# Attention and routed feed-forward on one core: the normalisation of tokens and context goes from VectorE to ScalarE, with new orders of all engines

## The edit

The layer normalisation of tokens and context of a batch is done by ScalarE as `x * rstd + nb`, with `nb = -mean * rstd` from one VectorE instruction, where VectorE did `(x - mean) * rstd`. TensorE gets `keep_warm(n)`, n products of a zero tile into the output bank, at places before and in the first three passes. Two transfers change places: the last part of the first context goes over ScalarE's queue, the four broadcast rows go over SyncE's behind the mask. All engines' orders are new; PE, DVE and ACT steps start at another place of the loop. `first_pass` to `third_pass` and the unrolled last steps are reordered in the same manner and left out below.

```diff
@@ sync
-            load(0)
+            sp.dma_start(x_all[:, 0:TT, :], x_t[:, 0:TT, :]).then_inc(batch_in[0], 16)
+            sp.dma_start(c_in[0][:, :, 0:DC], c_t[:, 0:TT, :]).then_inc(batch_in[0], 16)
             ...
+            sp.dma_start(row_b[:, :, :], rows.rearrange("(o r) d -> o r d", o=1).broadcast_to([P, 4, D])
+                         ).then_inc(rows_in, 16)
@@ tensor
+            def keep_warm(n):
+                for _ in range(n):
+                    pe.matmul(o_bank[:, 0:N], maskb[0][:, 0:P], maskb[0][:, 0:N], start=True, stop=True)
             def first_pass():
                 lat_transposes(0)
                 ctx_transposes(0)
+                keep_warm(4)
             ...
             def second_pass():
                 ...
+                keep_warm(6)
                 ...
                 q_transposes(0)
+                keep_warm(2)
                 k_transposes(0, 0)
+                keep_warm(3)
                 k_transposes(0, 1)
             def third_pass():
                 ...
+                keep_warm(5)
                 q_transposes(1)
             def step(t):
+                project_qk(t + 1, 1)
+                weighted_values(t - 1, 1)
+                scores(t, 4)
+                scores(t, 6)
+                project_ctx(t + 1, 0)
+                project_ctx(t + 1, 1)
+                prob_transposes(t, 0)
+                prob_transposes(t, 1)
+                out_projection(t - 1, kind_bank["y"])
                 project_v(t + 1)
-                prob_transposes(t, 0)
-                project_ctx(t + 1, 1)
-                out_projection(t - 1, kind_bank["y"])
-                prob_transposes(t, 1)
                 prob_transposes(t, 2)
+                prob_transposes(t, 3)
+                q_transposes(t + 1)
+                prob_transposes(t, 4)
+                ctx_transposes(t + 2)
                 lat_transposes(t + 2)
-                ctx_transposes(t + 2)
-                prob_transposes(t, 3)
-                prob_transposes(t, 4)
-                q_transposes(t + 1)
+                weighted_values(t, 0)
                 prob_transposes(t, 5)
-                weighted_values(t, 0)
                 ...
                 project_qk(t + 2, 0)
-                project_qk(t + 2, 1)
-                scores(t + 1, 4)
-                scores(t + 1, 6)
-                weighted_values(t, 1)
-                project_ctx(t + 2, 0)
+            pe.wait_ge(setup_p, 2)
             pe.wait_ge(vecs_in, 16)
+            keep_warm(5)
+            pe.wait_ge(mv_ready, 1)
+            keep_warm(5)
@@ vector
-            def normalise(b):
-                p = b % 2
+            def mean_products(b):
                 dve.wait_ge(rstd_ready, b + 1)
                 if b:
-                    dve.wait_ge(ps["cT"], b)
-                for j in range(TT):
-                    dve.tensor_scalar(ln[:, j, :], x_all[:, TT * b + j, :],
-                                      mv[:, j, 0:1], rstd[:, j:j + 1], ALU.subtract, ALU.mult)
-                    last = dve.tensor_scalar(cn[:, j, :], c_in[p][:, j, :],
-                                             mv[:, TT + j, 0:1], rstd[:, TT + j:TT + j + 1], ALU.subtract, ALU.mult)
-                last.then_inc(ln_ready, 1)
+                    dve.wait_ge(ln_ready, b)
+                dve.scalar_tensor_tensor(nb[:, :], mv[:, :, 0:1].rearrange("p t o -> p (t o)"), -1.0, rstd[:, :],
+                                         ALU.mult, ALU.mult).then_inc(nb_ready, 1)
@@ scalar
-            act.dma_start(row_b[:, :, :], rows.rearrange("(o r) d -> o r d", o=1).broadcast_to([P, 4, D])
-                          ).then_inc(rows_in, 16)
+            act.dma_start(c_in[0][:, :, DC:DC + DH], c_t[:, 0:TT, P:DC]).then_inc(batch_in[0], 16)
+            def normalise(b):
+                p = b % 2
+                act.wait_ge(nb_ready, b + 1)
+                if b:
+                    act.wait_ge(ps["lnT"], b)
+                    act.wait_ge(ps["cT"], b)
+                for j in range(TT):
+                    act.activation(ln[:, j, :], x_all[:, TT * b + j, :], ACT.Identity,
+                                   bias=nb[:, j:j + 1], scale=rstd[:, j:j + 1])
+                    last = act.activation(cn[:, j, :], c_in[p][:, j, :], ACT.Identity,
+                                          bias=nb[:, TT + j:TT + j + 1], scale=rstd[:, TT + j:TT + j + 1])
+                last.then_inc(ln_ready, 1)
             def step(t):
-                latent_values(t + 1)
-                copy_probT(t, 0)
+                exponentials(t, 4)
                 kv_out(t + 1, 0)
+                exponentials(t, 5)
                 kv_out(t + 1, 1)
                 exponentials(t, 6)
-                exponentials(t, 7)
+                copy_probT(t, 0)
+                normalise(t + 2)
+                latent_values(t + 1)
                 copy_probT(t, 1)
                 copy_probT(t, 3)
+                exponentials(t, 7)
                 ...
@@ gpsimd
             def inverse_std(b):
                 pool.wait_ge(mv_ready, b + 1)
+                if b:
+                    pool.wait_ge(ln_ready, b)
             def step(t):
-                ctx_low(t + 1)
                 scale_prob(t, 0)
                 scale_prob(t, 1)
+                ctx_low(t + 1)
                 ...
-                add_bo(t)
+                add_bo(t + 2)
```

More of the change, by code:

```diff
@@ L98, in build @@
         rstd = sb("rstd", [P, 4])
+        nb = sb("nb", [P, 4])
         ln = sb("ln", [P, TT, D])
@@ L178, in build @@
         mv_ready, rstd_ready, ln_ready, small_v = sem("mv_ready"), sem("rstd_ready"), sem("ln_ready"), sem("small_v")
+        nb_ready = sem("nb_ready")
         pool_step = sem("pool_step")
@@ L494, in first_pass, with second_pass @@
                 ctx_transposes(0)
+                keep_warm(4)
                 pe.wait_ge(wlat_lo_s, 1)
                 project_qk(0, 0)
+            def second_pass():
                 project_qk(0, 1)
@@ L499, in first_pass, with third_pass @@
                 project_ctx(0, 0)
-            def second_pass():
+                project_ctx(0, 1)
                 project_v(0)
-                project_ctx(0, 1)
+                keep_warm(6)
+                lat_transposes(1)
                 ctx_transposes(1)
-                lat_transposes(1)
                 q_transposes(0)
+                keep_warm(2)
                 k_transposes(0, 0)
+                keep_warm(3)
                 k_transposes(0, 1)
                 scores(0, 0)
+                scores(0, 2)
                 project_qk(1, 0)
+            def third_pass():
                 project_qk(1, 1)
-                scores(0, 2)
                 scores(0, 4)
                 scores(0, 6)
+                project_v(1)
                 project_ctx(1, 0)
-            def third_pass():
+                project_ctx(1, 1)
                 prob_transposes(0, 0)
+                lat_transposes(2)
                 prob_transposes(0, 1)
-                project_ctx(1, 1)
                 prob_transposes(0, 2)
+                ctx_transposes(2)
                 prob_transposes(0, 3)
[L523 to L526, removed]
+                keep_warm(5)
                 q_transposes(1)
                 weighted_values(0, 0)
+                prob_transposes(0, 4)
+                k_transposes(1, 0)
                 prob_transposes(0, 5)
-                k_transposes(1, 0)
+                prob_transposes(0, 6)
                 k_transposes(1, 1)
-                prob_transposes(0, 6)
                 prob_transposes(0, 7)
@@ L536, in third_pass @@
                 project_qk(2, 0)
[L537 to L541, removed]
-            def step(t):
+            def step(t):
+                project_qk(t + 1, 1)
[7 more added lines that the diff above has]
+                out_projection(t - 1, kind_bank["y"])
                 project_v(t + 1)
-                prob_transposes(t, 0)
-                project_ctx(t + 1, 1)
-                out_projection(t - 1, kind_bank["y"])
-                prob_transposes(t, 1)
                 prob_transposes(t, 2)
+                prob_transposes(t, 3)
+                q_transposes(t + 1)
+                prob_transposes(t, 4)
+                ctx_transposes(t + 2)
                 lat_transposes(t + 2)
-                ctx_transposes(t + 2)
-                prob_transposes(t, 3)
-                prob_transposes(t, 4)
-                q_transposes(t + 1)
+                weighted_values(t, 0)
                 prob_transposes(t, 5)
-                weighted_values(t, 0)
                 k_transposes(t + 1, 0)
@@ L576, in _ @@
                 step(t)
+            project_qk(B - 1, 1)
+            weighted_values(B - 3, 1)
+            scores(B - 2, 4)
+            scores(B - 2, 6)
+            project_ctx(B - 1, 0)
+            project_ctx(B - 1, 1)
+            prob_transposes(B - 2, 0)
+            prob_transposes(B - 2, 1)
+            out_projection(B - 3, kind_bank["y"])
             project_v(B - 1)
```

(177 more changed lines are left out.)

## The program it belongs to

```python
# x: 16 x 256 x 256 (batches, tokens, width), ctx: 16 x 256 x 192, float32
def xattn(ctx, latents, mask, ...):
    xn = layernorm(ctx, ln_x_g, ln_x_b)
    ln = layernorm(latents, ln_l_g, ln_l_b)
    q = ln @ Wq.T
    kv = concatenate([xn @ Wkv.T, ln @ Wlkv.T], axis=1)   # 512 keys
    k, v = kv[..., :256], kv[..., 256:]                   # 4 heads of 64
    attn = einsum(rmsnorm(q) * SCALE, rmsnorm(k))
    attn = softmax(where(mask, attn, -max))
    return (attn @ v) @ Wo.T + bo

x = x + xattn(ctx, layernorm(x), mask, ...)
# light FFN on all tokens; heavy FFN added for tokens picked by a top-k
x = x + ffn(layernorm(x), ...)
```

## Where the time went without the edit

| what | value |
|---|---|
| median of three runs | 611.55 us |
| profiled execution: its own time | 610.67 us |
| profiled execution: span | 608.5 us |
| busy PE, DVE, ACT, POOL over the span | 563.6, 493.9, 386.0, 327.3 us |
| PE busy from 410 to 500 us (feed-forward) | 89.54 of 90.00 us |
| chain that ended last, by engine | PE 54%, DVE 29%, ACT 6%, POOL 6% |

### Its profile

One profiled execution on the slowest core, in us unless ns is written; L12 is line 12 of the kernel. 1 busy time (PEld: TensorE's weight loads), 2 busy tenths in 40 slices (PEclk: granted clock), 3 DMA queues, 4 the chain that ended last, 5 costly groups with the idle time before them and its releaser, 6 DMA issues.

```text
span 608.5 us, 11340 instructions
## 1 busy us (share of the span) xinstructions
PE 563.6 (93%) x3828; PEld 467.0 (77%) x3828; DVE 493.9 (81%) x1285; ACT 386.0 (63%) x820; POOL 327.3 (54%) x373
## 2 busy tenths in 40 slices
PE   1689999899999999999999998999999999999996
PEld 1567777777777777777777786789899898999986
DVE  3677999999999999999999978588998756546354
ACT  3567977777877777777777776555454545445452
POOL 1658888988888877887887887340110101011000
PEclk9979999999999999999999999999999999999999
DMA  8501101101101101101100000000000021010111
GB/s 298 172 2 34 36 2 36 36 1 36 36 2 36 36 1 37 36 1 35 36 1 2 1 2 2 1 1 0 2 0 0 16 90 36 0 34 0 34 36 34
DMA packets 20031, 18.25 MB, mean 30 GB/s; under 512 B 5136, under 2 KB 18960, under 8 KB 19984
## 3 DMA queue, kind: packets, MB, share of 16 engines
q1 hardware_dynamic: 19696, 17.04, 8.8%
q10 hardware_dynamic: 288, 0.60, 0.4%
HBM read 13.45 MB, written 4.19 MB: 29 GB/s over the span
## 4 chain that ended last, share of the span: by engine, by line
PE 54%; DVE 29%; ACT 6%; POOL 6%; issue 3%; DMA 1%; SPq 0%; DVEq 0%; ACTq 0%; POOLq 0%
PE bank L450 17%; PE bank L434 16%; PE bank L264 14%; DVE prob L707 6%; DVE ln L657 3%; DVE cn L659 3%; DVE ss L679 2%; DVE qk L686 2%; POOL rr L1397 2%; PE bank L383 2%; ACT lnT L1095 2%; DVE h_lo L725 2%; PE bank L275 2%; DVE zT_lo L732 2%; DVE lnT_hi L666 2%
## 5 line engine op out<-in xcount | busy, mean ns | idle before, releaser
L1159 ACT ACTIVATE prob<-prob,mn 128x512 f32<-128x512 f32 x128 | 92.7, 741 | 24.9 <-DVE mn L707 24.8
L1296 ACT ACTIVATE prob<-bank,vecs_sb 128x512 f32<-128x512 f32 x72 | 49.6, 689 | 89.1 <-PE bank L434 88.6
L1410 POOL TENSOR_SCALAR prob<-prob,rden 128x512 f32<-128x512 f32 x128 | 91.4, 727 | 24.9 <-DVE rden L720 24.9
L876 DVE TENSOR_TENSOR h_lo<-prob,h_hi 128x512 fp32r<-128x512 f32 x72 | 56.7, 789 | 49.5 <-ACT h_hi L1301 48.7
L1503 POOL TENSOR_TENSOR x_all<-x_all,row_b 128x1024 f32 x8 | 19.5, 2433 | 142.6 <-DVE qk L860 142.6
L707 DVE CUSTOM_DVE_ANT_0 prob<-bank,maskb 128x512 f32<-128x512 f32 x128 | 83.8, 683 | 6.8 <-PE bank L264 6.3
L450 PE MATMUL bank<-w_hi,h_hi 128*128 128x256 f32 x288 | 82.6, 287 | 1.1 <-DVE h_lo L876 0.6
L450 PE MATMUL bank<-w_hi,h_lo 128*128 128x256 f32 x288 | 81.3, 282 | 0.0
L450 PE MATMUL bank<-w_lo,h_hi 128*128 128x256 f32 x288 | 81.2, 282 | 0.0
L1397 POOL TENSOR_TENSOR rr<-ss,neg_half 128x16 f32<-128x16 f32 (+1 forms) x32 | 74.5, 2329 | 2.7
L383 PE MATMUL bank<-vecs_sb,prob 128*128 128x128 f32 x512 | 69.5, 272 | 0.1
(11 more groups left out here) (156 smaller groups left out, 1488.8 us busy)
## 6 DMA issues: line engine op xcount, KB each, us to landing
x_all<-in_x SPq DMA_DIRECT2D x16, 256.0 KB, 2.9
out<-x_all SPq DMA_DIRECT2D x7, 512.0 KB, 3.0
c_in<-in_ctx_in SPq DMA_DIRECT2D x16, 192.0 KB, 2.9
x_all<-in_w SPq DMA_DIRECT2D x2, 1152.0 KB, 11.7
c_in<-in_ctx_in SPq DMA_DIRECT2D x16, 64.0 KB, 3.1
sq<-in_w_lat SPq DMA_DIRECT2D x1, 768.0 KB, 7.2
row_b<-in_rows ACTq DMA_DIRECT2D x1, 512.0 KB, 5.8
prob<-in_w_ctx SPq DMA_DIRECT2D x1, 512.0 KB, 8.1
```

What stands on the lines that cost most here:

```text
L876: dve.tensor_tensor(h_lo[m % 3][:, :], h_raw[m % 3], h_hi[m % 3][:, :].bitcast(F32), ALU.subtract).then_inc(h_lo_s, 1)
L1159: act.activation(prob[:, u, :], prob[:, u, :], ACT.Exp, bias=mn[:, u:u + 1], scale=-1.0, accum_out=den[:, u:u + 1]).then_inc(e_done, 1)
L1296: act.activation(h_raw[m % 3], bank[4 + m % 3][:, :], ACT.Gelu, bias=vh[:, 4 + m:5 + m]).then_inc(gelu_done, 1)
L1410: pool.tensor_scalar(prob[:, u, :], prob[:, u, :], rden[:, u:u + 1], 1.0, ALU.mult, ALU.mult).then_inc(p_ready, 1)
```

## A guess before measuring

VectorE was taken to bind the attention steps, with TensorE next at 21.4 us a step. The sum was 611.55 - 9.8 (steps) - 2.0 (start) = 599.8 us, in 8 of 10 cases between 592 and 608 us.

## On the chip

Faster: a run takes 3.2% less time than it did.

| kernel | median, us | runs | ratio to the kernel before, 95% interval |
|---|---|---|---|
| before | 611.61 | 4 | |
| changed | 591.77 | 4 | 0.9679 (0.9661 to 0.9697) |

The change takes 19.8 us off, 3.2%. The profiled execution took 593.11 us, its span is 591.3 us; it is the slowest of the four (the others took 591.5 to 591.9), while the profiled one of before was 0.9 us faster than its median. So the two traces show only 17.2 of the 19.8 us.

What follows compares the result with a forecast made beforehand.

Steps and rivals of the forecast that it cites:

- The start loses 2.0 us: Start: moved transfer about 1 us less, slower first normalisation takes 0.5 back, zero products 1.5 us; 2.0 us off in all.
- The steps lose 0.75 us each, 9.8 us in all: Attention steps of 22.49 us: relieving VectorE takes 0.75 us off each, 9.8 us over 13 steps.
- The bound of the sum: Attention steps: TensorE keeps 21.4 us of work a step and binds next, so at most 1.07 us comes out.
- VectorE falls from 21.9 to 18.9 us, ScalarE rises from 17.3 to 19.6 us a step: Attention steps: four normalising instructions (3.13 us) leave VectorE, a 0.15 us product comes in; ScalarE takes four at 0.57 us.
- the granted clock of 0.77 from 30 to 45 us: Start: some 7 us ran at 1.2 GHz; zero products keep TensorE active there, counted as 1.5 us.
- The feed-forward part stays: Feed-forward part: no change, with TensorE busy for 89.54 of 90 us.
- ScalarE's 2.3 us ahead of a copy could hold TensorE up: Attention steps: normalising ahead of ScalarE's transposed-tile copies delays TensorE beyond VectorE's relief, 0.5 us a step more than before.
- The way to the other side: Attention steps: strongest case for a slower kernel, ScalarE's normalising holding TensorE up, 618 us; chance of slower by over 0.2%: 0.11.

Runs made afterwards that it cites:

- second profile: The changed kernel run once more, unedited, and profiled again: 591.66 us, ratio 0.9675 to the kernel before.

## Review

### Why the prediction was wrong

The kernel takes 591.77 us in place of 611.6. The main cause is that VectorE was relieved of the normalisation **and** that all orders were made to fit a ScalarE that normalises; neither does it alone. Orders, zero products and transfers with VectorE still normalising gave 609.09 us (by the ratio 2.4 us of the 19.8), the normalisation on ScalarE within the old orders gave 645.35 us (34 us slower than before). Together they let TensorE work 21.8 to 21.9 of 22 us in the attention steps.

In what follows a step goes from VectorE's residual sum of one batch (the attention's output added to the tokens) to that of the next, and the start is all that lies ahead of the first such sum.

- **"The start loses 2.0 us."** This is the step that failed. The start lost 4.8 us in the profile of the change and 5.8 us in a second one. The forecast counted a transfer (1 us, less 0.5 for a slower first normalisation) and the zero products (1.5 us). What it put at nothing is the relief of VectorE: it was counted for the repeated steps only, while the second and third passes are steps as well. From TensorE's first score product, about 32 us in, to the first residual sum the changed kernel takes 34.9 us, and with VectorE normalising and all else as changed 37.5 us. So 2.6 us of the start are the relief. The transfers look too low as well: with both put back the kernel takes 593.95 against 591.66 us, 2.3 us more. The zero products were not clearly missed: without them it takes 593.70 us, 2.0 us more. These kernels ran on two chips; by the ratios to the kernel before it is 2.4 and 2.8 us, each open by some 1.3 to 1.4 us to either side by the intervals, which takes in the forecast 1.5 us for the zero products and just leaves out the 1 us for the transfers. The parts cannot be added up: 2.6, 2.3 and 2.0 make 6.9 us, and the start lost 4.8 to 5.8.
- **"The steps lose 0.75 us each, 9.8 us in all."** Between the residual sums of batches 0 and 12 a step lost 0.90 us (22.66 to 21.76 on average), 10.8 us in all; the last three batches, whose steps are unrolled, gave 0.2 us. The step after the change was forecast well, 22.49 - 0.75 = 21.74 us. What was off is the step before: 22.49 us was read from the middle of the stage, and the first two took 23.14 and 23.71 us. The bound of the sum, TensorE's 21.4 us of work a step, holds in late steps, which take 21.42 us; TensorE is idle there for 0.13 in 22 us.
- **"VectorE falls from 21.9 to 18.9 us, ScalarE rises from 17.3 to 19.6 us a step."** From batch 1 to batch 12 VectorE's busy time fell from 21.7 to 19.8 us a step, by 1.9 us and not by 3.0; ScalarE's rose from 16.9 to 19.0 us. Four normalising instructions keep ScalarE for 0.49 us each, not for the 0.57 us of the forecast. A part of VectorE's relief was given back: the mean product, estimated at 0.15 us, takes 0.34, and VectorE's high part of the context went from 417 to 951 ns for 128x512. GpSimd's scaling of 128x512 went from 722 to 874 ns. Others became faster in the new orders, as VectorE's high part of the tokens (798 to 534 ns). What an instruction takes hangs on what runs beside it: the four normalising ones on VectorE had taken 0.41 us each with GpSimd idle in the first pass and 0.78 us in the steps. The Trainium skill, in "SBUF — State Buffer", the section on two separate sides, has VectorE and GpSimd share a port pair that a GpSimd instruction, or one of VectorE in a two-port mode or with two inputs in SBUF, takes for its whole length while the other is blocked. The trace agrees that both engines' instructions slow down side by side; that it is this port, no run here isolates.
- **The clock was read from one stretch only.** The prediction had the granted clock of 0.77 from 30 to 45 us. A second stretch hid in the start: the first twelve 128x512 products of the kernel before, from 16.45 us, came 0.43 us apart for 3.5 us and 0.23 us apart after. In the changed kernel they are 0.23 us apart from the second one on. The Trainium skill, in "TensorE: Matmul & The Clock Gate", on what is actually happening, says that the array starts throttled and that activity releases it; the trace agrees, as the changed kernel has ten zero products from 3.80 us on, and the one without them shows the slow spacing again. Part of it is not gained: in the changed kernel the twelve products are done at 19.3 us, and TensorE then waits 1.13 us, until 20.45 us, for the low part of the context weights. The later zero products cost something too: in the one profile without them the stretch from the first score product to the first residual sum takes 34.2 us in place of 34.9.
- **"The feed-forward part stays."** Off by 1.4 us (1.7 us in the second profile). Its groups take 0.1 to 0.35 us less each, late ones 26.05 to 26.3 us in place of 26.4 to 26.5, with the same instructions. Every edited kernel has this, whatever its orders, also the one slower by 34 us: from the last residual sum to the end they take 211.4 to 211.7 us, and the kernel before, of which there is one profile, 213.1 us. What they share beside the edit is one more tile of 16 bytes a partition ahead of the others; a shift of addresses as the cause was not tried, so this stays open.
- **"ScalarE's 2.3 us ahead of a copy could hold TensorE up."** The way to the other side was real, but much stronger than its 618 us. With the normalisation on ScalarE and the old orders TensorE waits 2.7 us a step at the transposes of the normalised tiles, since eleven other instructions stand ahead of the normalisation in ScalarE's order; VectorE waits 4.5 us for a high part behind them, and the granted clock falls to 0.93 in some steps, which then take 25.93 us in place of 24.34. Taking the two transposes later in the order gave 25 of the 34 us back (620.25 us).

The sum: 9.8 + 2.0 = 11.8 us were forecast. 10.8 + 0.2 (steps), 4.8 (start) and 1.4 (feed-forward) make the 17.2 us between the two traces, so of the 5.4 us that were missing the start has 2.8, the feed-forward part 1.4 and the steps 1.2. That the medians differ by 19.8 us lies in the two profiled executions, one 0.9 us under its median, the other 1.3 us above.

### What to carry to other kernels

Work moved off the busiest engine pays only up to the next bound, and only if its new place is reached in time: look up where the consumer stands in its order, and what stands ahead of the work in the new engine's queue. Here the same move made the kernel 34 us slower within the old orders, and within the new ones it made 17 us of the 20 that were gained (609.09 against 591.77 us). A pipeline's first passes are steps too, so what shortens a step shortens them, and the start deserves a list of its own: transfers, zero products and the relief of the busiest engine were each worth 2 to 3 us there.

### What the runs showed of the hardware that was not expected

- The granted clock in the windows can miss a slow stretch at the start. Both of these windows of the kernel before hold seven matmuls in 2 us, of the same form and 0.43 us apart, one with a clock of 1.00 and one with 0.50 (stretch, length, busy us and instructions of TensorE, its weight loads, VectorE, ScalarE and GpSimd, clock, DMA share, GB/s):

```profile
18.00:20.00 2.00, 2.00 (x7) 1.52 (x6) 2.00 (x6) 0.62 (x2) 0.00 (x0) 1.00 1.11 349
...
34.00:36.00 2.00, 2.00 (x7) 1.29 (x8) 1.81 (x4) 0.00 (x0) 0.91 (x1) 0.50 0.00 0
```

- In the kernel with the normalisation on ScalarE and the old orders (645.35 us) TensorE stopped for up to 2.8 us in each step, but the granted clock fell in some steps only: 0.93 from 273.74 to 299.67 us and 1.00 in the steps beside it, which run the same instructions. Such a step took 1.6 us more. What decides which steps it falls in, no run here shows.
- The landing of the first weights differs between executions: the same kernel had them at 9.07 us and at 8.04 us, and its first residual sum of a batch at 66.72 us and at 65.71 us. A profile of one execution thus cannot weigh an edit of 1 us in the start.
